# One edge tile in 52 fetched row by row by SyncE and ScalarE, in place of a gather by GpSimd

**Trace summary.** The page is one execution under the profiler, slowest core; times in us unless marked ns, Lnnn a source line. Parts: engine busy times, 40 slices in busy tenths (PEclk is TensorE's granted clock), DMA queues, the critical chain, the costliest instruction groups (busy, mean ns, idle before and its releaser), DMA issues.

```text
span 2634.2 us, 40357 instructions
## 1 busy us (share of the span) xinstructions
PE 2188.8 (83%) x12399; PEld 2061.8 (78%) x12400; DVE 1413.7 (54%) x2295; ACT 632.6 (24%) x1445; POOL 1612.8 (61%) x1676
## 2 busy tenths in 40 slices
PE   1788985478888888888888888888888888888885
PEld 1677773268888888888888888888888888888884
DVE  2699996634444444444444444444444444444443
ACT  0522226322222222222222222222222222222221
POOL 1000006477777777777777777777777777777731
PEclk7799996555555555555555555555555555555555
DMA  7699970122222222222222222222222221222213
GB/s 157 218 337 336 341 286 23 38 54 54 53 52 53 53 53 53 53 53 52 53 53 53 53 53 52 53 53 52 53 53 53 53 53 53 53 53 53 52 32 86
DMA packets 129310, 226.66 MB, mean 86 GB/s; under 512 B 61856, under 2 KB 87621, under 8 KB 129285
## 3 DMA queue, kind: packets, MB, share of 16 engines
q0 software_dynamic: 51584, 105.75, 15.3%
q1 hardware_dynamic: 77701, 120.60, 14.2%
HBM read 219.83 MB, written 6.40 MB: 86 GB/s over the span
## 4 chain that ended last, share of the span: by engine, by line
POOL 51%; issue 23%; PE 12%; DMA 7%; ACT 3%; DVE 2%; SPq 1%; ACTq 0%; DVEq 0%; POOLq 0%
POOL rows L494 51%; PE pB L561 7%; DMA rows<-h_table,srcs 3%; DMA X<-in_x_dram 2%; DMA rows<-h_table 2%; PE pA L680 1%; PE pD L713 1%; PE pA L571 1%; ACT onehot L819 1%; ACT onehot L848 1%; ACT onehot L808 1%; ACT rows L934 0%; PE pD L585 0%; PE pC L579 0%; SPq L357 0%
## 5 line engine op out<-in xcount | busy, mean ns | idle before, releaser
L494 POOL DMA_INDIRECT rows<-h_table,srcs x1612 | 1523.3, 945 | 516.0 <-issue 516.0
L713 PEld LDWEIGHTS pD<-work,rows 128*128 128x128 f32 x3224 | 747.7, 333 | 6.7 <-DVE work L1310 1.3
L713 PE MATMUL pD<-work,rows 128*128 128x56 f32 x3224 | 730.8, 402 | 1.1 <-DVE work L1310 1.1
L680 PE MATMUL pA<-ident,rows 128*128 128x128 f32 x1612 | 462.9, 430 | 258.7 <-DMA rows<-h_table,srcs 255.6
L979 ACT ACTIVATE work<-pA 128x512 f32<-128x512 f32 x496 | 256.6, 517 | 1583.5 <-PE pA L680 1583.5
L680 PEld LDWEIGHTS pA<-ident,rows 128*128 128x128 f32 x1612 | 315.9, 239 | 294.7 <-issue 258.5
L688 PE MATMUL pB<-QK,work 128*128 x1612 | 356.7, 420 | 0.7 <-ACT work L979 0.7
L688 PE MATMUL pC<-QK,work 128*128 x1612 | 356.7, 420 | 0.7 <-ACT work L979 0.7
L688 PEld LDWEIGHTS pB<-QK,work 128*128 128x128 f32 x1612 | 351.3, 333 | 1.1 <-issue 1.1
L688 PEld LDWEIGHTS pC<-QK,work 128*128 128x128 f32 x1612 | 351.3, 333 | 1.1 <-issue 1.1
L464 POOL TENSOR_TENSOR work<-sums_norms,rows 128x625 f32<-128x625 f32 x10 | 14.9, 1490 | 405.2 <-ACT rows L902 404.9
(11 more groups left out here) (151 smaller groups left out, 1572.3 us busy)
## 6 DMA issues: line engine op xcount, KB each, us to landing
rows<-in_edge_attr_dram SPq DMA_DIRECT2D x124, 832.0 KB, 6.3
rows<-h_table,srcs POOLq DMA_INDIRECT x1612
X<-in_x_dram SPq DMA_DIRECT2D x1, 3125.0 KB
h_table<-rows SPq DMA_DIRECT2D x10, 312.5 KB
rows<-h_table SPq DMA_DIRECT2D x10, 312.5 KB
out_dram<-rows SPq DMA_DIRECT2D x10, 312.5 KB
srcs<-in_src_dram SPq DMA_DIRECT2D x124, 6.5 KB, 1.6
QK<-in_dst_dram SPq DMA_DIRECT2D x1, 799.5 KB, 12.8
```

The costliest lines, as they stand in the source:

```text
L494: pool.indirect_dma_start(out=rows[:, slot, j, :], out_offset=None, in_=h_table, in_offset=bass.IndirectOffsetOnAxis(ap=srcs[:, slot, j:j ...
L680: mm = pe.transpose(pA[:, 0, a * P:(a + 1) * P], rows[:, rows_slot, j, :], ident[:, :])
L713: mm = pe.matmul(agg_ps, rows[:, rows_slot, j, :], probs[:, j, :], start=(j == 0), stop=(j == J - 1))
```

**Old kernel.**

| what | value |
| --- | --- |
| time, median of 3 runs | 2640.01 us (2639.6 to 2641.14) |
| the profiled execution's own time | 2635.95 us |
| its span in the profile | 2634.2 us |
| TensorE matmul busy | 2188.8 us (83%) |
| VectorE busy | 1413.7 us (54%) |
| ScalarE busy | 632.6 us (24%) |
| GpSimd busy | 1612.8 us (61%) |
| granted clock of TensorE, 480 to 2560 us | 0.50 |
| DMA queue of GpSimd (software) | 51584 packets, 15.3% of 16 engines |
| DMA queue of SyncE (hardware) | 77701 packets, 14.2% of 16 engines |
| first and last gather start | 511.3 and 2524.6 us |

**Computes.**

```python
h = jnp.maximum(_layernorm(x, axis=-1), 0.0)
q = h @ Wq.T
k = h @ Wk.T
v = h @ Wv.T
scores = jnp.sum(q[dst] * k[src], axis=1) / jnp.sqrt(jnp.asarray(d, h.dtype))
max_per_dst = jax.ops.segment_max(scores, dst, num_segments=N)
exp = jnp.exp(jnp.clip(scores - max_per_dst[dst], -50.0, 50.0))
sum_per_dst = jax.ops.segment_sum(exp, dst, num_segments=N)
alpha = exp / (sum_per_dst[dst] + 1e-09)
agg = jax.ops.segment_sum(v[src] * alpha[:, None], dst, num_segments=N)
return jax.nn.relu(agg @ Wp.T + bp + h)
```

**Change tried.** The fourth group of every round has its tile 12 fetched otherwise. GpSimd leaves that gather out. SyncE reads the tile's indices into registers, 12 at a time (16 at a time in the first round), and issues one DMA per row, 96 of the 128 rows; ScalarE does the same for the other 32 rows, 8, 12 and 12 of them after the exponentials of the second to fourth group of the round before. In the first round SyncE fetches all 128. The rows land in `lone_rows`, two halves used in turn. SyncE's row issues stand in its program between the loads of indices for the four slots, a quarter behind each, and its loads of indices now begin after the table has been stored. TensorE waits for the rows before the fourth turn of that group. The diff, cut to its core:

```diff
+ROW_SLOT = 3
+ROW_TILE = 12
+LOADS = 16
+SP_ROWS = 96
+ACT_PARTS = (0, 8, 12, 12)
...
-        GATHER = 16 * J
+        GATHER = [16 * (J - 1 if i == ROW_SLOT else J) for i in range(RING)]
+        LONE_GATHER = 16 * P
+        ROUNDS = G // RING
...
-            for g in range(RING):
-                load_sources(group_sources(g), g, [])
-            with sp.Fori(1, G // RING - 1) as k:
+            def gather_lone_rows(half, quarter, rows):
+                loads = LOADS if rows == P else SP_ROWS // RING // 2
+                for first in range(quarter * rows // RING, (quarter + 1) * rows // RING, loads):
+                    _, nodes = nc.values_load_multi_w_load_instructions(
+                        lone_srcs[0:1, half, first:first + loads], engines=(mybir.EngineType.SP,), min_val=0, max_val=N - 1,
+                        skip_runtime_bounds_check_because="node indices of the graph, as for the indirect gathers")
+                    for p, node in enumerate(nodes):
+                        sp.dma_start(lone_rows[first + p:first + p + 1, half, :], h_table[bass.ds(node, 1), :]) \
+                            .then_inc(lone_gathered[half], 16)
+
+            def load_round(k, half, rounds, last=False, rows=SP_ROWS):
+                sp.wait_ge(lone_srcs_loaded[half], (rounds + 1) * 16)
                 for i in range(RING):
-                    load_sources(group_sources(k * RING + i), i, [(gathered[i], k * GATHER)])
...
+                    source = last_sources if last and i == RING - 1 else group_sources(k * RING + i)
+                    load_sources(source, i, [(gathered[i], k * GATHER[i])])
+                    if i == 0:
+                        wait_if(sp, agg_ready, (k - 1) * RING)
+                        sp.sem_inc(lone_turn, 1)
+                    gather_lone_rows(half, i, rows)
...
+            sp.wait_ge(h2_stored, 16 * CHUNKS)
+            load_round(0, 0, 0, rows=P)
+            with sp.Fori(0, (ROUNDS - 3) // 2) as h:
+                load_lone_sources(group_sources(h * 2 * RING + (2 * RING + ROW_SLOT)), 0)
+                load_round(h * 2 + 1, 1, h)
+                load_lone_sources(group_sources(h * 2 * RING + (3 * RING + ROW_SLOT)), 1)
+                load_round(h * 2 + 2, 0, h + 1)
...
                 for j in range(J):
+                    if slot == ROW_SLOT and j == ROW_TILE:
+                        continue
                     pool.indirect_dma_start(
...
+                    if rows_slot == ROW_SLOT and ROW_TILE in TURNS[q]:
+                        pe.wait_ge(lone_gathered[half], lone_times * LONE_GATHER)
...
+            def gather_act_rows(half, i, k):
+                first = sum(ACT_PARTS[:i])
+                if i == 1:
+                    act.wait_ge(agg_ready, k * RING)
+                    act.sem_inc(act_lone_turn, 1)
+                _, nodes = nc.values_load_multi_w_load_instructions(
+                    act_srcs[0:1, half, first:first + ACT_PARTS[i]], engines=(mybir.EngineType.Activation,),
+                    min_val=0, max_val=N - 1,
+                    skip_runtime_bounds_check_because="node indices of the graph, as for the indirect gathers")
+                for p, node in enumerate(nodes):
+                    p += SP_ROWS + first
+                    act.dma_start(lone_rows[p:p + 1, half, :], h_table[bass.ds(node, 1), :]) \
+                        .then_inc(lone_gathered[half], 16)
+
+            def ring_round(k, half, rounds, ahead=True, last=False):
+                if ahead:
+                    act.wait_ge(act_srcs_loaded[1 - half], rounds * 16)
+                    act.sem_inc(act_lone_turn, 1)
+                for i in range(RING):
+                    g = k * RING + i
+                    if not (last and i == RING - 1):
+                        copy_rowsT(g + 1, g + 1)
+                        make_unmask(1 - i % 2, g + 1)
+                    exps(i % 2, g, 2)
+                    if ahead and i >= 1:
+                        gather_act_rows(1 - half, i, k)
```

More of the change, by code:

```diff
@@ L150, in build @@
             for i in range(4))
+        lone_rows = work[:, J * P + 4 * J * W:J * P + 4 * J * W + 2 * D].rearrange("p (s d) -> p s d", d=D)
+        lone_srcs = work[0:1, J * P + 4 * J * W + 2 * D:J * P + 4 * J * W + 4 * D].bitcast(I32) \
+            .rearrange("p (s d) -> p s d", d=D)
+        act_srcs = work[0:1, J * P + 4 * J * W + 4 * D:J * P + 4 * J * W + 4 * D + 2 * (P - SP_ROWS)].bitcast(I32) \
+            .rearrange("p (s d) -> p s d", d=P - SP_ROWS)
         onehot = sb("onehot", [P, 2, J, W])
@@ L288, in build @@
         gather_turn = sem("gather_turn")
+        lone_srcs_loaded = [sem(f"lone_srcs_loaded{i}") for i in range(2)]
+        lone_gathered = [sem(f"lone_gathered{i}") for i in range(2)]
+        lone_turn = sem("lone_turn")
+        act_srcs_loaded = [sem(f"act_srcs_loaded{i}") for i in range(2)]
+        act_lone_turn = sem("act_lone_turn")
         gathered = [sem(f"gathered{i}") for i in range(RING)]
@@ L325, in build @@
         out_stored = [sem(f"out_stored{i}") for i in range(2)]
-        GATHER = 16 * J
+        GATHER = [16 * (J - 1 if i == ROW_SLOT else J) for i in range(RING)]
+        LONE_GATHER = 16 * P
+        ROUNDS = G // RING
+        assert ROUNDS % 2 == 1
         WIDE = G
@@ L395, in load_sources @@
                 sp.dma_start(srcs[:, slot], source).then_inc(srcs_loaded[slot], 16)
-            for g in range(RING):
-                load_sources(group_sources(g), g, [])
-            with sp.Fori(1, G // RING - 1) as k:
-                for i in range(RING):
-                    load_sources(group_sources(k * RING + i), i, [(gathered[i], k * GATHER)])
-            for g in range(G - RING, G - 1):
-                load_sources(group_sources(g), g % RING, [(gathered[g % RING], g // RING * GATHER)])
@@ L404, in _, with load_lone_sources @@
-            last_sources = src[LAST:E].rearrange("(p j) -> p j", j=J)
-            load_sources(last_sources, (G - 1) % RING, [(gathered[(G - 1) % RING], (G // RING - 1) * GATHER)])
+            def load_lone_sources(source, half):
+                with nc.allow_non_contiguous_dma(reason="one index of each partition, for the row addresses"):
+                    sp.dma_start(lone_srcs[:, half], source[:, ROW_TILE:ROW_TILE + 1].rearrange("p o -> o p")) \
+                        .then_inc(lone_srcs_loaded[half], 16)
@@ new lines, in _ @@
+            last_sources = src[LAST:E].rearrange("(p j) -> p j", j=J)
+            load_lone_sources(group_sources(ROW_SLOT), 0)
+            load_lone_sources(group_sources(RING + ROW_SLOT), 1)
+            sp.wait_ge(h2_stored, 16 * CHUNKS)
[5 more added lines that the diff above has]
+                load_round(h * 2 + 2, 0, h + 1)
@@ L406, in _ @@
+            load_lone_sources(last_sources, 0)
+            load_round(ROUNDS - 2, 1, ROUNDS // 2 - 1)
+            load_round(ROUNDS - 1, 0, ROUNDS // 2, last=True)
             with sp.If(wide > 0):
                 with sp.Fori(0, G - 1) as g:
-                    load_sources(group_sources(g), 0, [(gathered[0], (g + G // RING) * GATHER)])
-                load_sources(last_sources, 0, [(gathered[0], (G - 1 + G // RING) * GATHER)])
+                    load_sources(group_sources(g), 0, [(gathered[0], (g + G // RING) * GATHER[0])])
+                load_sources(last_sources, 0, [(gathered[0], (G - 1 + G // RING) * GATHER[0])])
@@ L670, in _, with row_tile, turn_rows @@
             TURNS = [range(0, 4), range(4, 7), range(7, 10), range(10, 13)]
-            def turn_rows(rows_slot, gathers, m, turns):
+            def row_tile(rows_slot, half, j):
+                if rows_slot == ROW_SLOT and j == ROW_TILE:
+                    return lone_rows[:, half, :]
+                return rows[:, rows_slot, j, :]
+            def turn_rows(rows_slot, times, m, turns, half=0, lone_times=0):
                 if turns[0] == 0:
-                    pe.wait_ge(gathered[rows_slot], gathers)
+                    pe.wait_ge(gathered[rows_slot], times * GATHER[rows_slot])
                 for q in turns:
+                    if rows_slot == ROW_SLOT and ROW_TILE in TURNS[q]:
+                        pe.wait_ge(lone_gathered[half], lone_times * LONE_GATHER)
                     wait_if(pe, rowsT_ready, m * 4 + q)
                     for a, j in enumerate(TURNS[q]):
-                        mm = pe.transpose(pA[:, 0, a * P:(a + 1) * P], rows[:, rows_slot, j, :], ident[:, :])
+                        mm = pe.transpose(pA[:, 0, a * P:(a + 1) * P], row_tile(rows_slot, half, j), ident[:, :])
                     mm.then_inc(rows_turned, 1)
@@ L705, in spread_top, with aggregate @@
                     .then_inc(top_spread, 1)
-            def aggregate(rows_slot, n, tiles):
+            def aggregate(rows_slot, n, tiles, half=0):
                 if tiles[0] == 0:
@@ L712, in aggregate @@
                 for j in tiles:
-                    mm = pe.matmul(agg_ps, rows[:, rows_slot, j, :], probs[:, j, :],
```

(41 more changed lines are left out.)

**Outcome.** Change in run time: -1.3%.

The changed kernel took 2606.91 us (2606.51 to 2607.6, 4 runs) against 2640.45 us (2639.6 to 2641.14, 4 runs) for the kernel before on the same chip: a ratio of 0.9874, interval 0.9861 to 0.9887, or 33.5 us less.

What follows compares the result with a forecast made beforehand. GpSimd's gathers were taken to set the pace from 511 to 2525 us. From 2640 us, minus 39 for 31 gathers, plus 2 for the table's store and 12 for the first round, came 2615 us, range 2600 to 2660.

Steps and rivals of the forecast that it cites:

- faster as the likeliest side: Sign of the whole change: faster was given 0.67, within 0.2% 0.08, slower 0.25.
- GpSimd sets the pace of the second layer: From 511 to 2525 us GpSimd's gathers set the pace; 31 fewer at 1.25 us each save 39 us.
- TensorE had room: TensorE needs about 14.3 us per group, standing 1.91 us for gathers, so it stays under the new 15.9 us.
- The clock: The stage's clock was taken as staying at 0.50.
- SyncE's price for a row: SyncE's 96 row issues a round: 0.48 to 0.62 us each with addresses, just fitting 0.66 us a row.
- ScalarE's issues: ScalarE's 8 to 12 issues, 5.8 us for 12, fit its idle time of some 8 us before a group's first copy.
- The way to slower: SyncE needs 0.70 us a row, a round lasts 67.2 us plus 1.7, GpSimd waits for sources: about 2765 us; slower 0.25.
- 12 us for the first round: First round: source loads behind 32 row issues take 15 to 20 us against 16.2 us of gathers, costing 12 us once.
- 2 us for the table's store: At the start, the sources wait for the table's store, costing some 2 us.

**Why the prediction was right.**

The forecast was 2615 us, in a range of 2600 to 2660, with faster as the likeliest side; the changed kernel took 2606.9 us against 2640.45 us before, 33.5 us less. The direction and the mechanism held; one term was sized too high.

**The main cause: GpSimd sets the pace of the second layer, and it now issues 31 gathers fewer.** The prediction said that each gather is 1.25 us on the path (945 ns and 0.3 us before it), so that 31 of them are worth 39 us. With that gather alone left out of the kernel before, and nothing fetched in its place, the time fell by 38.75 us (2637.36 to 2598.61 us; 34.5 to 43.3 us by the interval). With the gather put back into the changed kernel, and everything else of the change kept, the time was 2640.99 us, 3.6 us above the kernel before. So neither the longer loops of TensorE and ScalarE nor the moved loads of indices gave a gain that can be seen; the one issue in 52 did.

**TensorE had room, as said.** The prediction read from 1.91 us of standing per group that TensorE needs only about 14.3 us of a group's 16.2. After the change the short step is 15.06 us and TensorE still stands 0.71 us before it, 1.9 us before the others, waiting for gathers. The clock stayed at 0.50 through the stage, as the prediction took it.

**SyncE's price for a row fits, as said.** The estimate was 0.48 to 0.62 us a row with its address, where 0.66 us is the limit. Measured are 12.5 to 12.9 us for a quarter of 24 rows with the reading of addresses and the load of indices, 0.52 to 0.54 us a row. In 27 rounds SyncE stands 9.8 us on average for the aggregation that frees its buffer, so it is off the path.

**ScalarE's issues fit into its idle time, as said.** The forecast for 12 of them was 5.8 us in a gap of 8 us; they took 4.5 us, some 5.5 us with the reading of their addresses, and the gap before the next copy stayed 8.2 us long.

**The way to slower is real but was not reached.** The prediction named a SyncE that needs more than GpSimd's round as the strongest way to a slower kernel, at 0.70 us a row, a round of 68.9 us (67.2 and 1.7) and 2765 us. With all 128 rows given to SyncE the round did go at SyncE's pace and the kernel took 2767.1 us, 4.9% over the kernel before. That the two times are close is chance: it was 128 rows at some 0.52 us, and 5 us at every second round's end that the prediction didn't have. The 32 rows on ScalarE are what keeps the change on the good side.

**The step that was mis-sized: 12 us for the first round.** The prediction took 15 to 20 us for 32 row issues between two loads of indices, against 16.2 us of gathers, and so 12 us of waits once. The first three quarters took 16.4 to 16.7 us and the fourth, with the next loads behind it, 17.8 us (560.66 to 578.49 us). So three of the four starts waited under 0.4 us more than usual and only the second round's start waited 3.3 us: 3.5 us in all. The other start-up term, 2 us for the table's store, measured 2.4 us. With these, -38.7 + 2.4 + 3.5 = -32.8 us, against -33.5 us measured. That they agree so closely is partly luck. The interval of the measured gain is 29.8 to 36.7 us. The profiled run of the kernel before took 2635.95 us, less than its median, and from it to the changed kernel's the span fell by only 29.4 us (2634.2 to 2604.8); a term that the sum leaves out fits there, 3.6 us of longer gathers (1497.6 us in place of 1494.0, 1581 x 0.945). One plain DMA in place of the row issues removes the waits and gave 37.4 us in place of 33.5, in line with the waits' price, though the intervals of the two ratios overlap.

**What stays open.** In the trace of the changed kernel the mean gather is 947 ns, in that of the kernel before 945. That the row DMAs slow the gathers was expected and is not shown: with the same rows fetched and the gather put back it is 946 ns, as with one plain DMA and with the gather left out and nothing fetched, and 944 ns with all rows issued by SyncE. The cause of these 2 ns is open.

**What to carry to other kernels.**

Where one engine issues work at a fixed price and another stands at the end of every step for it, the gain from taking one issue away can be read beforehand: count times price, here 31 x 1.25 us, as long as the next engine's slack (1.9 us a group) isn't used up; no run took so much away that the slack ended, so this bound is argued and not measured. The work taken over needs its own round budget on the engine that gets it: four quarters of 24 rows, 12.9 us each, fit under a round of 63.9 us, while 32 rows a quarter made that engine the pace and left the kernel 130 us slower than before. The Trainium skill, "Perfetto Trace Analysis", DMA Optimizations, says that balancing DMAs across the engines that can issue them may help where descriptor generation is the bottleneck. This case agrees, with 33.5 us for one tile in 52, and also shows the other edge of it.

**What the runs showed of the hardware that was not expected.**

SyncE stops for some 5 us where its loop over two rounds returns: from 1547.65 to 1552.62 us with 128 row issues a round, and from 1568.38 to 1573.55 us with 96, where it falls into slack. With 128 row issues the list of SyncE's waits has no wait in these rounds, so no other engine holds it there. By its records the branch ends at 1547.84 us, the next instruction starts 2.6 us later and the one after it 2.0 us after that. The stop stands behind each of the 13 returns; the last pass, which doesn't jump back, goes on within 0.1 us. With one plain DMA in place of the row issues the loop over the same two rounds goes on within 0.3 us of its branch.

In the kernels that stop, the DMA queue for instructions moved 145 to 181 packets, where the kernel before and the one with a plain DMA had 12 and 13. In the stop from 1547.65 us it moved 2 packets; behind a return of the loop with a plain DMA (1535 to 1541 us) it moved none. The two lines are of the kernel with all rows on SyncE, and of the one with a plain DMA, over the whole run:

```profile
q14 instruction: 145, 1.19, 0.1%
```

```profile
q14 instruction: 13, 0.11, 0.0%
```

That the stop is the reading of the long loop's instructions fits all these numbers, but it isn't shown apart: no run changed the loop's length and left the row issues. The Trainium skill, "Runtime: NRT & Kernel Launch", Instruction fetch mechanics, states that a taken branch whose target lies outside the pages held makes the engine fetch the target by DMA before it goes on; the trace agrees with such a stall, 4.97 us long here.

A row issue costs ScalarE a little less than SyncE: 12 in 4.52 us (0.38 each) against 24 in 10.80 to 11.20 us, where 1.0 us is a reading of addresses (0.41 to 0.43 each). Such a reading of 12 addresses into registers takes SyncE 1.0 us, and one of 16 takes 1.2 us: two and a half to three row issues.
